# One block instead of two around a flag's branch, and the last residual added by the vector engine alone

### Which function is being tuned?

```python
def attention(x, ...):                      # 12 heads of 16 channels, 1024 tokens
    q, k, v = split(x @ qkv_w + qkv_b)      # the second layer adds a rank 4 adapter to q, k, v
    attn = (q * SCALE) @ k.T + rel_h[..., None] + rel_w[..., None, :]
    return (softmax(attn) @ v) @ proj_w + proj_b

x = x + attention(group_norm(x), layer 0)
x = x + attention(group_norm(x), layer 1)
```

### What was edited?

The two blocks become one. Each engine runs its fast program, waits for the semaphore that says that the flag is set, loads the flag and branches; SyncE waits for the stores behind its branch. The barrier between the programs goes; where the exact program is taken, its engines meet on a counter of its own. In the last layer TensorE makes no identity products, and VectorE adds all four residual tiles; ScalarE's copies out, its `Sqrt` warm-up and its table load behind the last exponential go. VectorE's four small operations that reduce the record to one value a partition now stand ahead of the residual.

```diff
     for oc in range(NC2):
-        if oc:
+        if oc and not closing:
             for n in range(NHALF):
                 nc.tensor.matmul(last_unit(t, NHALF * oc + n), t.ident[0:CH, 0:CH], t.x[:, oc, half(n)], start=False, stop=False)
...
-    if not exact:
+    if not exact and not last:
 
         nc.scalar.activation(t.warm[:], t.eps[:], ACT.Sqrt)
...
+def add_residual(nc, dve, t, S, oc):
 
     for n in range(NHALF):
-        u = LAST_UNITS.index((n, 0))
+        u = LAST_UNITS.index((n, oc))
         dve.wait_ge(S.proj_done, u + 1)
-        x = t.x[:, 0, half(n)]
+        x = t.x[:, oc, half(n)]
         nc.vector.tensor_tensor(x, last_unit(t, u), x, ALU.add).then_inc(S.x_new, 1)
...
-        store_image(sp, t, LAST_UNITS, [((S[1].x_new, S[1].x_moved)[oc], n + 1) for n, oc in LAST_UNITS], G, out)
-        sp.wait_ge(G.out_stored, 16 * NC2 * NHALF)
+        store_image(sp, t, LAST_UNITS, [(S[1].x_new, u + 1) for u in range(len(LAST_UNITS))], G, out)
...
-        end_layer(nc, dve, t, S[1])
         dve.wait_ge(G.checked, LAYERS * PAIRS)
         nc.vector.tensor_reduce(t.low[:], t.lows[:], AX_X, ALU.min)
         nc.vector.tensor_reduce(t.high[:], t.highs[:], AX_X, ALU.max).then_inc(G.extremes, 1)
...
         nc.vector.scalar_tensor_tensor(t.row_ok[:], t.high[:], INVERSE_HIGH, t.low_ok[:], ALU.is_le, ALU.mult
                                        ).then_inc(G.row_checked, 1)
+        for oc in range(NC2):
+            add_residual(nc, dve, t, S[1], oc)
         dve.wait_ge(G.turned, 1)
         nc.vector.tensor_reduce(t.all_ok[:], t.acc[1][0:1, 0:128], AX_X, ALU.min).then_inc(G.all_checked, 1)
         dve.wait_ge(G.all_checked, 1)
         nc.vector.tensor_copy(t.in_range[:], t.all_ok[:]).then_inc(G.flag_set, 1)
-        dve.wait_ge(G.flag_set, 1)
-
-def if_out_of_range(eng, t, program):
+def if_out_of_range(eng, t, G, program):
+
+    eng.wait_ge(G.flag_set, 1)
     ok = eng.value_load(t.in_range[0:1, 0:1], min_val=0, max_val=1)
     with eng.If(ok < 1):
         program()
...
+            sp.wait_ge(G.out_stored, 16 * NC2 * NHALF)
+            sp.sem_inc(G.arrived, 1)
             sp.wait_ge(G.cleared, 1)
             sp.drain()
...
-        if_out_of_range(sp, t, program)
+        if_out_of_range(sp, t, G, program)
+        sp.wait_ge(G.out_stored, 16 * NC2 * NHALF)
...
-        with nc.Block() as block:
-            fast_program(nc, block, t, G, S, W, x_loaded, io, shared, scratch, out)
         used = sum((held.all for held in (*S, *W)), x_loaded)
         with nc.Block() as block:
-            S, W, x_loaded = semaphores_anew(nc, block, t, G, scratch, used, own)
-            exact_program(nc, block, t, G, S, W, x_loaded, io, shared, scratch, out)
+            sync, gpsimd, tensor, scalar, vector = fast_program(nc, t, G, S, W, x_loaded, io, shared, scratch, out)
+
+            @block.sync
+            def _(sp):
+                sync(sp)
...
```

More of the change, by code:

```diff
@@ L241, in __init__ @@
         self.cleared = sem("cleared")
+        self.arrived = sem("arrived")
 class Tiles:
@@ L511, in store_layer, with tensor_layer @@
             pool.dma_start(dst, src.bitcast(F32)).then_inc(S.h_stored, 16)
-def tensor_layer(nc, pe, t, S, W, proj_w, G, exact, clock, hooks, x_moved=None):
+def tensor_layer(nc, pe, t, S, W, proj_w, G, exact, clock, hooks, x_moved=None, closing=False):
     def keep_clock(products):
@@ L607, in score_unit @@
         for n in range(NHALF):
-            last = nc.tensor.matmul(dst[:, half(n)], t.k[p % 2][:, e, bass.ts(KEY_TILES[s], 128)],
+            product = nc.tensor.matmul(dst[:, half(n)], t.k[p % 2][:, e, bass.ts(KEY_TILES[s], 128)],
                                     t.q[p % 2][:, KEY_TILES[s] % VARIANTS, e, half(n)], start=True, stop=stop)
             if not stop:
-                last = nc.tensor.matmul(dst[:, half(n)], t.minus1[:], t.max_row[:, e, half(n)], start=False, stop=True)
-        last.then_inc(S.s_done, 1)
+                product = nc.tensor.matmul(dst[:, half(n)], t.minus1[:], t.max_row[:, e, half(n)], start=False, stop=True)
+        product.then_inc(S.s_done, 1)
     def values(p, s, probs):
@@ L721, in tensor_layer, with scalar_layer @@
             project(last_unit(t, NHALF * oc + n), oc, n, half(n), 1, start=False).then_inc(S.proj_done, 1)
-def scalar_layer(nc, act, t, S, W, G, exact, sums_used=None):
+def scalar_layer(nc, act, t, S, W, G, exact, sums_used=None, last=False):
     act.wait_ge(S.var_done, 1)
@@ L741, in take_v @@
             dst = t.v[:].rearrange("p i s r -> p s i r")[:, 2 * u:2 * u + 2, :, 2 * HD * e:2 * HD * e + HD]
-            last = nc.scalar.activation(dst, bank[:, :, :, e], ACT.Copy)
-        last.then_inc(S.v_taken, 1)
+            taken = nc.scalar.activation(dst, bank[:, :, :, e], ACT.Copy)
+        taken.then_inc(S.v_taken, 1)
     for i in range(QK_SPLITS - 1):
@@ L964, in vector_layer, with end_layer @@
             add(unit, c, t.banks[u % 4])
-def end_layer(nc, dve, t, S, stats_done=None):
+def add_residual(nc, dve, t, S, oc):
     for n in range(NHALF):
-        u = LAST_UNITS.index((n, 0))
+        u = LAST_UNITS.index((n, oc))
         dve.wait_ge(S.proj_done, u + 1)
-        x = t.x[:, 0, half(n)]
+        x = t.x[:, oc, half(n)]
         nc.vector.tensor_tensor(x, last_unit(t, u), x, ALU.add).then_inc(S.x_new, 1)
-    if stats_done is None:
-        return
+def end_layer(nc, dve, t, S, stats_done):
+    add_residual(nc, dve, t, S, 0)
     for n in range(NHALF):
@@ L1033, in store_image, with fast_program, fast_sync @@
         eng.dma_start(out[c, :, half(n)], t.x[:, c, half(n)]).then_inc(G.out_stored, 16)
-def fast_program(nc, block, t, G, S, W, x_loaded, io, shared, scratch, out):
-    @block.sync
-    def _(sp):
+def fast_program(nc, t, G, S, W, x_loaded, io, shared, scratch, out):
+    def fast_sync(sp):
         load_image(sp, t, shared["x"], x_loaded)
@@ L1045, in _, with fast_gpsimd @@
             sync_layer(nc, sp, t, S[layer], G, scratch, False)
-        store_image(sp, t, LAST_UNITS, [((S[1].x_new, S[1].x_moved)[oc], n + 1) for n, oc in LAST_UNITS], G, out)
-        sp.wait_ge(G.out_stored, 16 * NC2 * NHALF)
-    @block.gpsimd
-    def _(pool):
+        store_image(sp, t, LAST_UNITS, [(S[1].x_new, u + 1) for u in range(len(LAST_UNITS))], G, out)
+    def fast_gpsimd(pool):
         pool.dma_start(t.onehot, shared["onehot"]).then_inc(G.onehot_loaded, 16)
@@ L1081, in _, with fast_tensor @@
         store_layer(nc, pool, t, S[1], scratch)
-    @block.tensor
-    def _(pe):
+    def fast_tensor(pe):
         def adapters(j):
@@ L1094, in _, with fast_scalar, fast_vector @@
         tensor_layer(nc, pe, t, S[0], W[0], t.proj_w[0], G, False, CLOCK[0], hooks)
-        tensor_layer(nc, pe, t, S[1], W[1], t.proj_w[1], G, False, CLOCK[1], {}, x_moved=S[0].x_moved)
+        tensor_layer(nc, pe, t, S[1], W[1], t.proj_w[1], G, False, CLOCK[1], {}, x_moved=S[0].x_moved, closing=True)
         pe.wait_ge(G.row_checked, 1)
         nc.tensor.transpose(t.acc[1][0:1, 0:128], t.row_ok[:], t.ident[:]).then_inc(G.turned, 1)
-    @block.scalar
-    def _(act):
+    def fast_scalar(act):
         act.dma_start(t.averages[:], shared["averages"]).then_inc(G.averages_loaded, 16)
         scalar_layer(nc, act, t, S[0], W[0], G, False, sums_used=S[1].stats_done)
-        scalar_layer(nc, act, t, S[1], W[1], G, False)
-    @block.vector
-    def _(dve):
+        scalar_layer(nc, act, t, S[1], W[1], G, False, last=True)
+    def fast_vector(dve):
         def second_weights():
@@ L1141, in _ @@
         nc.vector.tensor_copy(t.in_range[:], t.all_ok[:]).then_inc(G.flag_set, 1)
-        dve.wait_ge(G.flag_set, 1)
-def if_out_of_range(eng, t, program):
+    return fast_sync, fast_gpsimd, fast_tensor, fast_scalar, fast_vector
+def if_out_of_range(eng, t, G, program):
+    eng.wait_ge(G.flag_set, 1)
     ok = eng.value_load(t.in_range[0:1, 0:1], min_val=0, max_val=1)
@@ L1149, in if_out_of_range, with exact_gpsimd, program, exact_program @@
         program()
-def semaphores_anew(nc, block, t, G, scratch, used, own):
+def exact_gpsimd(nc, pool, t, G, scratch, used, own):
     renewed = []
-    @block.gpsimd
-    def _(pool):
-        def program():
[L1159 to L1176, removed]
+    def program():
+        pool.wait_ge(G.arrived, 4)
+        nc.clear_and_free_semaphores(used)
+        pool.sem_inc(G.cleared, 1)
+        renewed.extend(own("exact", True))
+        S = renewed[0]
+        for layer in range(LAYERS):
+            repeat_q(nc, pool, t, S[layer])
+            store_layer(nc, pool, t, S[layer], scratch)
+    if_out_of_range(pool, t, G, program)
+    return renewed
+def exact_program(nc, t, G, S, W, x_loaded, io, shared, scratch, out):
+    def exact_sync(sp):
+        def program():
+            sp.wait_ge(G.out_stored, 16 * NC2 * NHALF)
+            sp.sem_inc(G.arrived, 1)
             sp.wait_ge(G.cleared, 1)
@@ L1186, in program, with exact_tensor @@
             sp.wait_ge(G.out_stored, 16 * 2 * NC2 * NHALF)
```

(57 more changed lines are left out.)

### What does the profiler show before the change?

How to read it: one execution, slowest core, us unless ns; L and a number is a source line. 1 busy time by engine, 2 the same in 40 slices (tenths; PEclk the granted TensorE clock), 3 DMA queues, 4 the chain that set the end, 5 groups by cost and what they waited for, 6 DMA issues and landing times.

```text
span 330.0 us, 4296 instructions; the slowest of 8 cores (325.8 to 330.0 us)
## 1 busy us (share of the span) xinstructions
PE 305.8 (93%) x1625; PEld 162.5 (49%) x1625; DVE 156.9 (48%) x260; ACT 236.0 (72%) x273; POOL 40.9 (12%) x46
## 2 busy tenths in 40 slices
PE   8799998999999999999989895799999999999980
PEld 8768985334444343333267895443333444333220
DVE  1788634422492526360687762442526161813060
ACT  1367534999699999999247652599999999999810
POOL 5744103140210000000005110300000000000000
PEclk9799556999999999999999755699999999999997
DMA  7416876597394959500003487656778787820011
GB/s 162 89 36 107 222 104 116 173 175 130 57 123 82 131 86 129 74 0 0 2 1 62 84 230 95 141 154 91 102 113 108 105 112 105 117 45 0 2 48 56
DMA packets 14267, 31.10 MB, mean 94 GB/s; under 512 B 3320, under 2 KB 5176, under 8 KB 14240
## 3 DMA queue, kind: packets, MB, share of 16 engines
q1 hardware_dynamic: 12416, 24.68, 48.6%
q0 software_dynamic: 1712, 6.01, 5.5%
q10 hardware_dynamic: 112, 0.07, 0.1%
HBM read 7.94 MB, written 6.03 MB: 42 GB/s over the span
## 4 chain that ended last, share of the span: by engine, by line
PE 81%; DMA 5%; DVE 4%; ACT 4%; issue 1%; SPq 1%; POOL 1%; ACTq 0%; DVEq 0%
PE scores L608 33%; PE acc L619 28%; PE scores L596 5%; PE scores L635 4%; DMA q<-split 3%; PE acc L564 2%; DMA x<-in_x 2%; PE acc L596 2%; ACT q_parts L735 2%; PE scores L554 2%; DVE q L865 2%; ACT probs_ring L773 1%; PE scores L718 1%; PE acc L1016 1%; PE acc L345 1%
## 5 line engine op out<-in xcount | busy, mean ns | idle before, releaser
L773 ACT ACTIVATE probs_ring<-scores 128x1024 f32<-128x1024 f32 x192 | 186.0, 1023 | 32.0 <-PE scores L608 32.0
L608 PE MATMUL scores<-q,k 128*128 128x512 f32 x384 | 117.4, 430 | 6.7 <-DMA q<-split 5.5
L608 PEld LDWEIGHTS scores<-q,k 128*128 128x128 f32 x384 | 66.8, 193 | 93.4 <-issue 39.1
L619 PE MATMUL acc<-probs_ring,v 128*32 128x512 f32 x768 | 102.6, 606 | 1.3 <-ACT probs_ring L773 1.3
L893 DVE CAST q<-q 112x2048 fp32r<-112x2048 f32 x36 | 43.9, 1275 | 36.8 <-DMA q<-split 14.9
L898 DVE STREAM_TRANSPOSE turned<-acc 128x512 f32<-128x512 f32 x12 | 8.6, 716 | 88.4 <-PE acc L619 88.4
L619 PEld LDWEIGHTS acc<-probs_ring,v 128*32 128x32 f32 x768 | 15.2, 108 | 37.7 <-issue 32.2
L498 POOL CAST q_parts<-q_parts 32x1024 fp32r<-32x1024 f32 x12 | 12.4, 1034 | 91.0 <-ACT q_parts L735 90.1
L596 PE MATMUL scores<-q_parts,tables 96*128 96x192 f32 x96 | 20.8, 389 | 1.6 <-issue 0.9
L596 PEld LDWEIGHTS scores<-q_parts,tables 96*128 96x128 f32 x96 | 20.0, 301 | 1.9 <-issue 1.0
L554 PE MATMUL scores<-q,split 96*128 96x512 f32 x72 | 18.8, 408 | 1.3 <-DVE q L865 0.7
(11 more groups left out here) (84 smaller groups left out, 167.8 us busy)
## 6 DMA issues: line engine op xcount, KB each, us to landing
q<-split SPq DMA_DIRECT2D x24, 256.0 KB, 5.5
scratch_h<-q POOLq DMA_DIRECT2D x8, 640.0 KB, 6.8
q<-scratch_h SPq DMA_DIRECT2D x80, 64.0 KB
k<-late SPq DMA_DIRECT2D x36, 128.0 KB, 7.8
q<-q_parts SPq DMA_DIRECT2D x12, 256.0 KB, 6.9
q<-q_parts SPq DMA_DIRECT2D x12, 128.0 KB, 7.3
q<-q SPq DMA_DIRECT2D x16, 64.0 KB
x<-in_x SPq DMA_DIRECT2D x4, 192.0 KB, 5.2
```

Source lines behind the costliest of these rows:

```text
L608: last = nc.tensor.matmul(dst[:, half(n)], t.k[p % 2][:, e, bass.ts(KEY_TILES[s], 128)], t.q[p % 2][:, KEY_TILES[s] % VARIANTS, e, half(n) ...
L619: last = nc.tensor.matmul(t.acc[p % 2][VW * m:VW * (m + 1), :], t.v[:, p, KEY_TILES[s], HD * e:HD * e + VW], probs[:, e, half(n)], start=( ...
L773: nc.scalar.activation(t.probs[n % P_RING][:, e, :], score_buffer(t, m)[:], ACT.Exp, bias=-SHIFT).then_inc(S.exp_done, 1)
```

### How fast was the old version?

| what | value |
|---|---|
| time, median of 3 runs | 332.04 us (331.19 to 332.11) |
| the profiled execution's own time | 331.77 us |
| span of its slowest core | 330.0 us (all cores: 325.8 to 330.0) |
| TensorE matmul busy | 305.8 us, 93% |
| ScalarE busy | 236.0 us, 72% |
| VectorE busy | 156.9 us, 48% |
| GpSimd busy | 40.9 us, 12% |
| granted TensorE clock on the slowest core | 0.910 |

### Did it help?

The kernel now needs 1.1% less time.

The changed kernel took 327.72 us (median of 4 runs, 327.18 to 327.89), the kernel before 331.67 us beside it (331.19 to 332.11). That is 3.95 us less between the medians. The ratio is 0.9892, with a 95% interval of 0.9864 to 0.9919, which by itself stands for 3.6 us less.

The account below looks back on a forecast made before the run. Behind the last pair of heads a serial chain from projection to last barrier was taken to bound the kernel, with no engine busy. 3.1 + 0.7 = 3.8 us off 332.04 gave 328.2 us, between 326.8 and 330.0.

Parts of the forecast that it names:

- The main cause: Ahead of the branch: the first barrier and the wait for the stores go, flag's load starts about 3.1 us earlier.
- The second term: Last projection and residual: identity products go, small operations fill idle time, so the flag is set 0.7 us earlier.
- What was to stay as it was: From the flag's load to TensorE's arrival in the last barrier: 5.4 us, perhaps a microsecond less or more.
- The rival: TensorE's branch, without the barrier's wait, takes 3.1 us longer and more: 332.5 us; no chance of its own given.

### Why was the prediction right?

The forecast was 328.2 us and the kernel took 327.72, well inside the range given. The forecast was a fall of 3.8 us from 332.04 us, the median of three runs; with a fourth run that median is 331.67, and the measured fall 3.95 us. Its terms, one by one:

The main cause: the branch over the exact program needed only the flag but waited for the stores. In the old kernel the flag's write started at 321.00 us and took 0.14, the stores landed near 324.0, SyncE entered the first barrier at 324.2, and TensorE loaded the flag at 324.5; behind that came its branch of 4.30 us, which ended last. The prediction put the gain from overlapping the two at 3.1 us. It was 3.3: the gap from the written flag to TensorE's load went from 3.3 us to under 0.1. The forecast had counted only to the barrier's release at 324.3, and the load started 0.2 us behind it. Run with this part alone (one block, the residual as before), the kernel took 327.84 us where the old one took 330.93. With the whole change, but every engine waiting for the stores ahead of its load of the flag, it took 329.52 us, the same as a kernel with two blocks and the new residual (329.55). Most of the lost time was the wait, then; the barrier behind it and the start of the second block made the load no more than some 0.4 us later.

The second term: without the identity products, which took 1.96 us of TensorE, and with the small operations in VectorE's idle time, the flag would come 0.7 us earlier. It came 0.97 us earlier (320.03 against 321.00). The four additions ran as forecast, at about 0.62 us each from 317.32 to 319.80; the forecast had them end at 319.9. The rest of the missing quarter of a microsecond lies in the last two operations on the flag, put at some 0.5 us with gaps: the reduction of the transposed record, which had its input since 318.58, started even as the last addition ended, and the flag was written at 320.17, 0.37 us behind the additions. The order mattered by itself: with the small operations behind the additions the flag's write came 0.98 us later, and the stretch from the last weighted sum to the end grew from 14.4 to 15.1 us on the slowest core (on all eight, from 14.1 to 14.5 up to 15.1 to 15.5). The clock alone could not part these two kernels, with 328.07 us in seven runs against 327.72 in four.

What was to stay as it was did so nearly: TensorE's load of the flag grew from 0.49 to 0.67 us and its branch from 4.30 to 4.41. That closes the account: 3.3 + 0.97 - 0.18 - 0.11 = 4.0 us, the 330.0 - 326.0 us of the spans. The forecast was short by 0.2 us in the first term and by a quarter of a microsecond in the second, and had not counted the 0.3 us that load and branch took back. That the sum came out within 0.2 us is owed in part to these errors' opposite signs.

The rival, that the branch is a fetch of far instructions which so far ran ahead in the barrier's wait, would have shown as a TensorE branch of over 7 us, as the fetch would no longer have had that wait to run in. None of the eight cores shows it: the branch took 4.14 to 4.44 us before and 4.13 to 4.53 us after. That such a branch is long at all is in line with the Trainium skill, page "Runtime: NRT & Kernel Launch", section on instruction fetch mechanics, which says that a taken branch to a target outside the fetched window stalls for a DMA fetch of it. The traces agree as far as they go: on the slowest core 7 packets of the instruction queues fall into TensorE's branch in either kernel. No run here moved the target to test it.

The gains of the residual's change and of the single block do not add up: 1.7 us for the first alone and 3.2 us for the second alone, from the traces of the slowest cores, against 4.0 us together. The clock parts each from the kernel before, but not the single block alone (327.84 us) from the whole change (327.72). With two blocks the cheaper residual pays through earlier stores; with one block those no longer count, and it pays only through the earlier flag.

### What carries over to other kernels?

When the profile ends in a stretch without a busy engine, list what each engine does there and what each step needs: here a decision that needs a flag of one element stood behind stores that it doesn't need, and running the two side by side, alone, took 3.1 us off, where the cheaper arithmetic ahead of it, alone, took 1.4. Wait for the output stores as late as possible, on the one engine that issued them, beside whatever else is slow to finish. When two changes shorten the same wait, measure each alone before their gains are added.

### What did the runs show of the hardware?

- TensorE's branch over the exact program took 4.26 to 4.41 us on the slowest core of each of the six kernels, and 4.13 to 4.68 us on all their cores; TensorE was the last engine in the last barrier on each of those slowest cores. ScalarE and VectorE branch in 0.05 to 0.07 us, but reach that barrier only 3.9 and 3.5 us later (325.0 and 324.8 us in the kernel after, with branches at 321.1 and 321.3). What TensorE's time is made of stays open.
- The load of one flag from SBUF into a register took 0.48 to 0.55 us in the kernel before and 0.63 to 0.70 in the kernel after, over the five engines of the slowest core; over all eight cores 0.47 to 0.55 and 0.57 to 0.94. In the latter the DMA engines were 92% busy with the stores meanwhile; in the former they were idle. With one block alone both are seen in one kernel: TensorE's load took 0.49 us with idle DMA engines, SyncE's 0.68 us while they were 87% busy. At 64%, in the kernel with the small operations behind the additions, TensorE's load took 0.49 again. How the stores slow the load is not shown.
- The four stores of 192 KB, issued on SyncE's queue, took 2.3 us from issue to landing before and 2.4 after (medians). The Trainium skill, page "DMA: Bandwidth & Descriptors", section on the anatomy of one DMA, gives for GpSimd's path a fit of 2.0 us plus the bytes over 436 GB/s, which for 192 KB makes an estimate of 2.45 us; on SyncE's queue, another path, the four stores took 2.2 to 2.4 us before and 2.3 to 2.5 after, close to it.
